# Five seams of a two-layer transformer kernel: when waits are taken, and in what order

## The edit

Five places are edited, no arithmetic is added or dropped. (1) The matmul that sums the ternary weights' magnitudes goes to PSUM bank OO instead of SC[1], between the first two projections of the second step, and DVE reads it there in that step; the first scores no longer wait for that read, the first mixing does. (2) The first attention's output projection goes pass by pass over two sequences instead of sequence by sequence, and waits for the second head's high and low halves only ahead of the passes that read them. (3) The transposes, copies and low halves of the last norm's second batch half move from unit 2 of the last network to unit 4. (4) `finish` of a batch moves from behind the subtraction of its step to between the row maximum and the subtraction. (5) In the last block POOL copies the first values and makes the first half of the second keys ahead of its norm power, and makes the second half after DVE's gated products are done.

```diff
--- before.py
+++ after.py
@@ -674,6 +674,11 @@
                             add_sine(1)
                         if tail:
                             residual(0)
+                        if isinstance(p, int) and (p, c) == (0, 1):
+                            dve.wait_ge(totalled, 1)
+                            dve.tensor_scalar(w_mean[:, :], OO[:, 0:2], 1.0 / (FF0 * D), EPS, ALU.mult, ALU.max).then_inc(mean_done, 1)
+                            dve.wait_ge(mean_done, 1)
+                            dve.reciprocal(recip[:, :], w_mean[:, :]).then_inc(mean_done, 1)
                         if proj:
                             rotate(2)
                         if tail:
@@ -682,11 +687,7 @@
                             rotate(3)
                             add_sine(3)
                         if is_first(p, c):
-                            dve.wait_ge(totalled, 1)
-                            dve.tensor_scalar(w_mean[:, :], SC[1][:, 0:2], 1.0 / (FF0 * D), EPS, ALU.mult, ALU.max).then_inc(mean_done, 1)
                             norm.vector_low(dve, 0, 1)
-                            dve.wait_ge(mean_done, 1)
-                            dve.reciprocal(recip[:, :], w_mean[:, :]).then_inc(mean_done, 1)
                         if attn and not proj:
 
                             hold(dve, added, p, 2, c - 2, 1)
@@ -737,8 +738,6 @@
 
                             if e == 0:
                                 hold(pe, rotated, p, 4, c - 1, 3)
-                                if isinstance(p, int) and (p, c) == (0, 1):
-                                    pe.wait_ge(mean_done, 1)
                                 mask_scores(pe, SC[0][:, :], SC[1][:, :])
                             for b in range(HB):
                                 cols = slice(b * S, (b + 1) * S)
@@ -756,6 +755,8 @@
                             hold(pe, turn_evac, p, 2, c - 1, e)
                             hold(pe, v_evac, p, 2, c - 1, 1)
                             hold(pe, mix_evac, p, 2, c - 1, e - 1)
+                            if isinstance(p, int) and (p, c, e) == (0, 1, 0):
+                                pe.wait_ge(mean_done, 1)
                             for b in range(HB):
                                 last = pe.matmul(OO[:, b * S:(b + 1) * S], v[h][:, b, e * 128:(e + 1) * 128],
                                                  probsT[e][:, b * S:(b + 1) * S], start=True, stop=True)
@@ -763,19 +764,23 @@
 
                         def project_out(j):
 
-                            hold(pe, out_lo, p, 2, c - 2, 1)
+                            hold(pe, out_lo, p, 2, c - 2, 0)
                             if c == 0 and j == 0:
                                 pe.wait_ge(lo_done, p * 4 + (2 if proj else 1))
                             if attn:
                                 hold(pe, exped, p, 2, c - 1, j)
                             else:
                                 hold(pe, added, p, 2, c - 3, j)
-                            for b in range(2):
-                                t0 = (2 * j + b) * S
-                                passes = [(o, w, e) for e in range(2) for o, w in ((oT_hi, w_hi), (oT_hi, w_lo), (oT_lo, w_hi))]
-                                for i, (o, w, e) in enumerate(passes):
+                            passes = [(o, w, e) for e in range(2) for o, w in ((oT_hi, w_hi), (oT_hi, w_lo), (oT_lo, w_hi))]
+                            for i, (o, w, e) in enumerate(passes):
+                                if i == 3:
+                                    hold(pe, out_hi, p, 2, c - 2, 1)
+                                if i == 5:
+                                    hold(pe, out_lo, p, 2, c - 2, 1)
+                                for b in range(2):
+                                    t0 = (2 * j + b) * S
                                     last = pe.matmul(SC[j][:, b * 256:(b + 1) * 256], o[e][:, t0:t0 + S], wo(w)[:, e, :],
-                                                     start=(i == 0), stop=(i == len(passes) - 1))
+                                                     start=(i == 0 and b == 0), stop=(i == len(passes) - 1 and b == 1))
                             last.then_inc(summed, 1)
                         if attn:
                             if isinstance(p, int) and (p, c) == (0, 1):
@@ -784,6 +789,11 @@
                             scores(1)
                         if proj:
                             project_qk(0)
+                            if isinstance(p, int) and (p, c) == (0, 1):
+                                pe.wait_ge(ones_ready, 1)
+                                pe.wait_ge(abs_done, 2)
+
+                                pe.matmul(OO[:, 0:2], ones[:, :], abs_sums[:, :], start=True, stop=True).then_inc(totalled, 1)
                             project_qk(1)
                         if is_first(p, c):
                             norm.tensor(pe, 0, 1)
@@ -816,11 +826,6 @@
                             mix(1)
                         if proj:
                             project_v(1)
-                        if is_first(p, c):
-                            pe.wait_ge(ones_ready, 1)
-                            pe.wait_ge(abs_done, 2)
-
-                            pe.matmul(SC[1][:, 0:2], ones[:, :], abs_sums[:, :], start=True, stop=True).then_inc(totalled, 1)
                     over_three(pe, PAIRS, step)
 
 
@@ -1854,13 +1859,17 @@
                     for i in range(2):
                         pool.memset(values[i][:, :, HD:HD + 1], 1.0).then_inc(ones_set, 1)
                         pool.memset(values[i][:, :, HD + 1:VW], 0.0).then_inc(ones_set, 1)
+                    copy_values(0)
+                    masked_keys(pool, keys[1], 1, 0)
                     norm.pool(pool, 4, 0)
                     rms_factor()
-                    for o in range(B):
-                        if o:
+                    for e in range(2):
+                        hold(pool, s["og_ready"][e], PAIRS, 1, -1, 0)
+                    masked_keys(pool, keys[1], 1, 1)
+                    for o in range(1, B):
+                        if o >= 2:
                             for kt in range(KT):
-                                if o >= 2:
-                                    pool.wait_ge(scored, 2 * (o - 2) + 2)
+                                pool.wait_ge(scored, 2 * (o - 2) + 2)
                                 masked_keys(pool, keys[o % 2], o, kt)
                         copy_values(o)
                         if o == 1:
@@ -1970,7 +1979,7 @@
                         act.activation(hidden_hi[0:r, m, :], hidden[u % 2][0:r, :], ACT.Copy).then_inc(hidden_high, 1)
                     for u, (c, m) in enumerate(units):
                         r = HC[m]
-                        if u == 2:
+                        if u == 4:
                             norm.scalar(act, 3, 1)
                         act.wait_ge(projected, 2 * u + 1)
                         if u >= 2:
@@ -2001,12 +2010,14 @@
                         xs = x[:, HB + 2 * j:HB + 2 * j + 2, :]
                         dve.tensor_tensor(xs, xs, SUM[j][:, :].rearrange("p (b n) -> p b n", b=2), ALU.add).then_inc(s["added"], 1)
 
-                    def shift(u):
+                    def shift(u, done=None):
 
                         dve.wait_ge(scored, u + 1)
                         if u >= 2:
                             dve.wait_ge(shifted, u - 1)
                         dve.tensor_reduce(gmax[u % 2][:, :], sc[u % 2], AX.X, ALU.max).then_inc(maxed, 1)
+                        if done is not None:
+                            finish(done)
                         dve.wait_ge(maxed, u + 1)
                         if u >= 2:
                             dve.wait_ge(turned, of(u - 2, 1))
@@ -2033,7 +2044,7 @@
                     scale_and_gate(0)
                     scale_and_gate(1)
                     for u in range(STEPS):
-                        shift(u)
+                        shift(u, u // 2 - 2 if u % 2 == 0 and u >= 4 else None)
                         if u == 1:
                             slot_residual(0)
                             slot_residual(1)
@@ -2042,8 +2053,6 @@
                             norm.vector_stats(dve, 4, 1)
                         if u == 3:
                             norm.vector_apply(dve, 4, 1)
-                        if u % 2 == 0 and u >= 4:
-                            finish(u // 2 - 2)
                         if u in (5, 7):
                             shift_weights(names[u // 2 - 2])
                         if u == 9:
```

## What the kernel has to compute

```python
x = x + L0_attn(norm(x))    # 16 heads: semantic and rotary scores, causal softmax, @ v, @ wo
x = x + L0_xattn(norm(x))   # sigmoid(Q^T K / sqrt(128)) against ctx
x = x + L0_ffn(norm(x))     # ternary weights: round(w / mean|w|) clipped to -1..1, quantized rows, gelu
x = x + L1_attn(norm(x))    # 16 heads, 64 slots each, gated rms norm, @ Wo
x = x + L1_xattn(norm(x))   # 16 heads, causal softmax over ctx (keys and values are ctx)
x = x + L1_ffn(norm(x))     # silu(h @ gate) * (h @ up) @ down, integer weights and scales
```

## The kernel as it stood

| what | number |
|---|---|
| time, median of 3 runs (lowest to highest) | 905.35 us (904.1 to 905.52) |
| the profiled execution: its time, and its span | 905.07 us, 903.2 us |
| PE busy, share of the span | 824.5 us, 91% |
| DVE busy | 708.8 us, 78% |
| ACT, POOL busy | 572.8 us, 505.5 us |
| mean granted TensorE clock | 0.974 |
| 764 to 842 us (cross attention): PE, DVE, POOL busy of 78 us | 61.9, 70.8, 41.3 us |
| DVE's last rotation of a key before the first scores | ends at 28.54 us |
| first four of the eight gated products (DVE L1995), by the chain of waits | 2.95 us |
| POOL's first work on keys and values in the last block | 771.11 to 773.99 us |
| POOL's product for the low half of the up weights | 810.77 to 813.94 us |

### One profiled run, no edit

One profiled execution on the slowest core, in us unless ns is written; L12 is line 12 of the kernel. 1 busy time (PEld: TensorE's weight loads), 2 busy tenths in 40 slices (PEclk: granted clock), 3 DMA queues, 4 the chain that ended last, 5 costly groups with the idle time before them and its releaser, 6 DMA issues. The chain is left out here.

```text
span 903.2 us, 17019 instructions
## 1 busy us (share of the span) xinstructions
PE 824.5 (91%) x5694; PEld 698.7 (77%) x5694; DVE 708.8 (78%) x1150; ACT 572.8 (63%) x1388; POOL 505.5 (56%) x425
## 2 busy tenths in 40 slices
PE   5799999999999777789999999999999996888798
PEld 4688888888888656677888888888888886766687
DVE  6867867867877788689888888888888885799633
ACT  5666666666665455567777767776778774575522
POOL 4576576576575400357776667676767665556100
PEclk9899999999999889999999999999999998799999
DMA  9210110110100000101010010101010000200001
GB/s 303 84 47 1 46 46 0 46 46 0 46 13 1 1 1 1 59 0 60 1 39 19 0 58 0 58 0 58 0 58 0 13 2 31 73 1 2 1 1 47
DMA packets 9272, 28.56 MB, mean 32 GB/s; under 512 B 1520, under 2 KB 6192, under 8 KB 7056
## 3 DMA queue, kind: packets, MB, share of 16 engines
q1 hardware_dynamic: 9232, 28.04, 8.8%
HBM read 26.98 MB, written 1.05 MB: 31 GB/s over the span
## 5 line engine op out<-in xcount | busy, mean ns | idle before, releaser
L156 PE MATMUL bank_pair<-xT_hi,a_w_hi 128*128 128x512 f32 x256 | 110.8, 433 | 1.5 <-DVE xT_lo L147 1.5
L156 PE MATMUL bank_pair<-xT_lo,a_w_hi 128*128 128x512 f32 x256 | 101.8, 398 | 0.0
L156 PE MATMUL bank_pair<-xT_hi,a_w_lo 128*128 128x512 f32 x256 | 101.7, 397 | 0.0
L156 PE MATMUL bank_pair<-a_w_hi,xT_hi 128*128 128x256 f32 (+1 forms) x256 | 92.4, 361 | 5.5 <-POOL a_w_lo L1173 3.6
L1192 POOL TENSOR_TENSOR a_swapped<-a_swapped,rope 128x512 f32<-128x512 f32 x64 | 88.7, 1406 | 9.2 <-ACT a_swapped L1266 9.2
L453 POOL TENSOR_TENSOR a_swapped<-a_swapped,rope 128x512 f32<-128x512 f32 x32 | 50.1, 1567 | 66.6 <-ACT a_swapped L559 66.6
L156 PE MATMUL bank_pair<-a_w_hi,xT_lo 128*128 128x256 f32 (+1 forms) x256 | 86.2, 337 | 0.0
L156 PE MATMUL bank_pair<-a_w_lo,xT_hi 128*128 128x256 f32 (+1 forms) x256 | 86.1, 336 | 0.0
L558 ACT ACTIVATE a_swapped<-bank_pair 32x512 f32<-32x512 f32 x32 | 18.9, 590 | 66.8 <-PE bank_pair L156 60.7
L528 ACT ACTIVATE og<-bank_pair,a_nmax 128x128 f32<-128x128 f32 x128 | 45.0, 376 | 23.9 <-DVE a_nmax L617 23.9
L156 PEld LDWEIGHTS bank_pair<-xT_hi,a_w_hi 128*128 128x128 f32 x256 | 49.0, 192 | 12.8 <-DVE a_qT L1387 4.7
(11 more groups left out here) (271 smaller groups left out, 2711.1 us busy)
## 6 DMA issues: line engine op xcount, KB each, us to landing
slot_w_raw<-in_w SPq DMA_DIRECT2D x8, 1280.0 KB, 5.5
a_w_raw<-in_w SPq DMA_DIRECT2D x7, 1024.0 KB, 4.7
x_ffn_w<-in_ffn_w SPq DMA_DIRECT2D x2, 1024.0 KB, 9.4
x<-in_x SPq DMA_DIRECT2D x2, 512.0 KB, 5.7
a_w_raw<-in_w SPq DMA_DIRECT2D x2, 512.0 KB, 7.6
ctx<-in_ctx SPq DMA_DIRECT2D x1, 1024.0 KB, 16.3
out<-x SPq DMA_DIRECT2D x4, 256.0 KB, 2.5
f_gate_f<-in_ffn_gate SPq DMA_DIRECT2D x1, 704.0 KB, 4.0
```

The costliest lines, as they stand in the source:

```text
L156: last = pe.matmul(out, w, x, start=(kts[0] == 0 and i == 0), stop=(kts[-1] == KT - 1 and i == len(passes) - 1))
```

## Measured

Run time stayed within half a per cent, down by 0.25%.

The changed kernel takes 903.44 us, the median of 20 executions (899.33 to 906.29); the kernel before took 905.29 us beside it (903.06 to 907.06). The ratio is 0.9975 with a 95% interval of 0.9967 to 0.9984: faster by 1.4 to 3.0 us, where 5.5 us were forecast. The profiled execution took 904.4 us, with a span of 902.6 us.

What follows compares the result with a forecast made beforehand. PE was taken to bound most of the kernel, each edit priced by the wait ending last: 0.3 + 0.6 + 2.7 + 0 + 1.9 = 5.5 us, giving 899.8 us, 8 times in 10 between 896.8 and 902.6 us.

Steps and rivals of the forecast that it cites:

- the output passes: First block's end: PE starts the last output projection some 2 us earlier, but DVE's residuals end the block; about 0.6 us gained.
- The finishing of the cross batches: Causal cross attention: addition avoids POOL's product, up to 2.2 us of DVE, but subtractions come 1.1 us later; net zero.
- The strongest way to the other side: Cross attention: later subtractions stall PE 1.1 us at six even steps, ending near 906.5 us; chance of slower 0.03.
- The last norm's second half: Last network: unit 2 starts 2.3 us sooner, matmuls regain 1 to 1.7, less 1 us of later transposes; about 2.7 us.
- The second keys: Last block: eight gated products take 3.99 us while POOL makes keys and values; holding POOL back gains 1.9 us.
- The ternary sum: First scores: their 4.38 us wait for the weights' mean mostly stays, because of the rotated key; about 0.3 us gained.

## Looking back

### Why the prediction was wrong about the size

The forecast was 5.5 us faster; measured were 1.9 us in the medians, 1.4 to 3.0 by the interval. The main cause is the new order of the first attention's output passes. Alone in the kernel before it made the kernel slower, 907.74 us against 904.95, by 2.0 us by the ratio 1.0022 (0.6 to 3.4 us by its interval, 1.0007 to 1.0038), where 0.6 us faster was forecast. With the other four edits and not this one the kernel took 901.04 us against 905.09, ratio 0.9959 (0.9944 to 0.9975): 3.7 us faster, 2.3 to 5.1 by the interval, where these four were forecast at 4.9 together.

**The step that failed: the output passes.** The prediction saw that TensorE would start the first block's last output projection some 2 us earlier and that the block's end belongs to VectorE's residuals, and priced the gain at the block's end as 0.6 us; there it measured 0.75. What it left out, and so put at nothing, is the other side of the same fact. TensorE, done earlier but with the same barrier ahead, sits idle 3.00 us in the changed kernel instead of 1.05, and the next block starts at the low clock. Before, the low clock of this seam fell on the projection itself (0.53 of 2.4 GHz) and was over when the next block began. With only that edit the granted clock over the next block's first 16 matmuls was 0.56 instead of 1.00, and from their start to the first mixing it took 6.27 us instead of 3.69. In the changed kernel it took 6.56. This stage took 3.68 or 3.69 us in all three profiled kernels without the edit, and 6.56, 6.27, 5.16 and 3.68 in the four with it and nothing added at the block's end. With 16 transposes that nobody reads added there it took 5.30, and the kernel took 901.06 us, ratio 0.9954 (0.9941 to 0.9967) against 0.9975 for the changed kernel. The Trainium skill, in "TensorE: Matmul & The Clock Gate", Part 1, says of this clock that "the default state is throttled, and activity releases the throttle", and that the number of slow matmuls varies from run to run of one kernel; the traces agree, with a clock of 0.53 behind 3.00 us of idle time and 1.00 behind 1.05, and with 16 matmuls that took 6.72, 5.32 and 3.85 us in three kernels with the same code up to there.

That the edit costs time is measured; how is in part argued. That idle time, and not some other effect of the earlier passes, lowers the clock there rests on the traces and on the filling, whose clock was still 0.68 with 1.88 us idle, while one execution with the edit kept the full clock behind 2.21 us: what decides between the two stays open. A second low stretch, in the slot attention (22.00 us instead of 20.47), came in the changed kernel and in the one with the passes alone, not in the other six. Whether it follows from the first was not tried. Nor does the cost show beside every other edit: with the closing division of the last moved batch put back, putting the output passes back too changed 899.38 us to 898.88, which is not resolved.

**The finishing of the cross batches.** For moving each batch's closing division ahead of the subtraction net zero was forecast, and with every batch put back the changed kernel took 903.71 us, ratio 0.9978 against 0.9975: zero within the noise. Both halves were there: the addition that GpSimd held for 2.70 us took 0.42, and the later subtractions delayed TensorE. The strongest way to the other side, a stall of 1.1 us at each of six even steps, came in part: against the kernel with every batch put back, TensorE's wait for the exponentials grew by 0.55 to 1.05 us at four of them, and a wait of 2.19 us at another step went, so that the sums are 8.40 and 8.34 us. The move costs most at its last step: the last batch's division put back alone gave 899.38 us, ratio 0.9939 (0.9922 to 0.9957); in its profile TensorE's wait in that step fell from 3.45 to 1.60 us, and its transposes behind it from 1.97 us to 1.18. Not all of these 4.1 us are the division's: with it moved, and the output passes put back, the transposes took 1.18 us as well, behind a wait of 3.44 us, and against that execution the stretch from the last block's first row maximum to the last network is only 1.02 us shorter.

On the addition, the Trainium skill says in "SBUF — State Buffer", Who interferes with whom, that a VectorE instruction with two SBUF inputs contends with a GpSimd instruction that reads SBUF. The traces agree: 2.70 and 1.32 us where the addition meets a long GpSimd product, each time to 0.3 us after that product's end (814.23 behind 813.94 us before, 836.63 behind 836.36 after), and 0.42 where it does not.

**The last norm's second half.** Forecast 2.7 us, measured 2.51 (61.07 to 58.56 us from the last network's first product to the end), the same within 0.03 us in each kernel with the edit.

**The second keys.** Forecast 1.9 us, measured 1.79 (10.54 to 8.75 us from the last block's start to its first row maximum); the eight gated products fell from 3.99 to 2.19 us.

**The ternary sum.** Forecast 0.3 us. The scores follow the rotated key by 0.14 us instead of 0.34, so 0.2 us of it shows; it was not tried alone.

With the measured terms the sum is 0.2 - 2.0 + 2.5 + 0 + 1.8 = 2.5 us, inside the measured 1.4 to 3.0. The term of -2.0 has an interval of its own of 2.8 us, so that this agreement is rough.

### What to carry to other kernels

Before an engine is made to finish sooner, look at what it waits for next: where another engine sets the end of the stage, the time won becomes idle time, and on TensorE that can cost more behind the barrier than was gained ahead of it (0.75 us gained, up to 2.9 lost). Read the granted clock in the first stretch after each seam, not only the busy time inside it. Price an edit that is repeated over a loop's steps step by step, and its last step by itself: moved in every batch the division was worth nothing (903.44 us against 903.71), and left where it was in the last batch alone the kernel took 899.38 us.

### What the runs showed that was not expected

Sixteen transposes whose result nobody reads did not slow the kernel and likely made it faster (0.9954 against 0.9975). The same code runs at either clock from one execution to the next: with the early passes the first 16 matmuls of the cross attention took 6.72, 6.43, 5.32 and 3.85 us in four kernels that are alike up to that point or nearly so. Executions of the changed kernel scatter from 899.33 to 906.29 us (those of the kernel before beside it from 903.06 to 907.06, in another set from 901.73 to 907.43). The granted clock goes with it: over the whole execution it was 0.975 to 0.979 in the four fastest and 0.970 in the three slowest. The first block alone differed by 4.4 us between two profiled kernels with the same code up to there, with a granted clock of 0.94 from 32 to 60 us in the slower of them and 1.00 in the other. Single profiles, and medians of six, are to be read with that in mind.
